# State loop of a Mamba block: the drive products of all four channel tiles in one VectorE instruction

## What was changed

GpSimd no longer multiplies drive. VectorE multiplies all four tiles in one instruction of 128 x 2048, with one semaphore in place of two. GpSimd waits until 15 scans are done before it goes on to the FFN's products.

```diff
-            for n in range(NS):
-                if n < 2:
-
-                    pool.wait_ge(a_du, pool_tiles(n))
-                pool.wait_ge(a_B[n // B_CHUNK], 16)
-                need(pool, a_scan, n - 1)
-                tiles = pool_tiles(n)
-                nc.gpsimd.tensor_tensor(drive[:, n % 2, 0:tiles], du[:, 0:tiles, :],
-                                        bc(Brow[:, n, :].unsqueeze(1), [P, tiles, S]), ALU.mult
-                                        ).then_inc(a_drive_pool, 1)
-
+            pool.wait_ge(a_scan, NS - 1)
             for t in range(F_RAW, F_SPLIT):
                 ffn_scaled(t)
                 ffn_lo(t)
...
-            def drive_rest(n):
+            def drives(n):
                 dve.wait_ge(a_B[n // B_CHUNK], 16)
-                tiles = pool_tiles(n)
-                nc.vector.tensor_tensor(drive[:, n % 2, tiles:], du[:, tiles:, :],
-                                        bc(Brow[:, n, :].unsqueeze(1), [P, ET - tiles, S]), ALU.mult
-                                        ).then_inc(a_drive_dve, 1)
+                nc.vector.tensor_tensor(drive[:, n % 2], du[:, :, :], bc(Brow[:, n, :].unsqueeze(1), [P, ET, S]), ALU.mult
+                                        ).then_inc(a_drive, 1)
...
-            drive_rest(0)
+            drives(0)
...
             for n in range(NS):
                 dve.wait_ge(a_decay, n + 1)
-                dve.wait_ge(a_drive_pool, n + 1)
-                dve.wait_ge(a_drive_dve, n + 1)
+                dve.wait_ge(a_drive, n + 1)
...
                 if n + 1 < NS:
-                    drive_rest(n + 1)
+                    drives(n + 1)
```

More of the change, by code:

```diff
@@ L33 @@
 CONVOLVED = (0, 1, 3, 2)
-def pool_tiles(n):
-    return 3 if n else 2
 FFN_ORDER = (1, 0)
@@ L293, in build @@
      a_xdps, a_xdbl, a_dt, a_abs, a_relu, a_exp, a_one, a_lost, a_rl, a_ln, a_delta, a_du, a_xdTps, a_xdT, a_relu_act, a_Bout,
-     a_decay, a_drive_pool, a_drive_dve, a_scan, a_turn, a_tap, a_y, a_ysc, a_ysum, a_gated, a_x) = (
+     a_decay, a_drive, a_scan, a_turn, a_tap, a_y, a_ysc, a_ysum, a_gated, a_x) = (
         sem("a_" + s) for s in
@@ L297, in build @@
          "xdps", "xdbl", "dt", "abs", "relu", "exp", "one", "lost", "rl", "ln", "delta", "du", "xdTps", "xdT", "relu_act",
-         "Bout", "decay", "drive_pool", "drive_dve", "scan", "turn", "tap", "y", "ysc", "ysum", "gated", "x"))
+         "Bout", "decay", "drive", "scan", "turn", "tap", "y", "ysc", "ysum", "gated", "x"))
     a_delta_pool = sem("a_delta_pool")
```

## What the kernel has to compute

```python
delta = softplus(dt_proj(dt_lo) + dt_proj_b)
A = -exp(A_log)
def step(state, xs):
    d_t, B_t, C_t, u_t = xs
    dA = exp(d_t[..., None] * A)
    state = state * dA + (d_t * u_t)[..., None] * B_t[:, None, :]
    y_t = einsum('ben,bn->be', state, C_t)
    return state, y_t
```

## The kernel as it stood

| | |
|---|---|
| time, median of 3 runs | 508.17 us (506.83 to 508.99) |
| profiled execution, its span | 505.4 us, slowest of 8 cores (496.1 to 505.4) |
| busy VectorE (DVE) | 385.4 us, 76% |
| busy TensorE (PE) | 395.5 us, 78% |
| busy GpSimd (POOL) | 269.3 us, 53% |
| busy ScalarE (ACT) | 255.2 us, 51% |
| scans, L1058, 16 | 106.9 us |
| share of the chain that ended last: scans L1058 | 18% of the span |

### Profiler output for the unedited kernel

One profiled execution on the slowest core, in us unless ns is written; L12 is line 12 of the kernel. 1 busy time (PEld: TensorE's weight loads), 2 busy tenths in 40 slices (PEclk: granted clock), 3 DMA queues, 4 the chain that ended last, 5 costly groups with the idle time before them and its releaser, 6 DMA issues.

```text
span 505.4 us, 6166 instructions; the slowest of 8 cores (496.1 to 505.4 us)
## 1 busy us (share of the span) xinstructions
PE 395.5 (78%) x2236; PEld 326.1 (65%) x2236; DVE 385.4 (76%) x466; ACT 255.2 (51%) x398; POOL 269.3 (53%) x159
## 2 busy tenths in 40 slices
PE   5785457464844489888898898988988979779997
PEld 2235345343532357777787797987987769669996
DVE  2989999999999984645767968878778764954443
ACT  3466435353544424445647657757766665243330
POOL 1747545353535711788656656686786423706540
PEclk9877777889695579999999989999999989968888
DMA  8958000000000006464216262123230003333301
GB/s 214 311 185 224 2 0 0 0 1 0 1 0 0 0 7 181 132 183 166 64 42 170 68 202 67 61 62 84 64 141 27 0 1 126 125 126 125 126 1 42
DMA packets 9103, 42.08 MB, mean 83 GB/s; under 512 B 976, under 2 KB 1104, under 8 KB 7408
## 3 DMA queue, kind: packets, MB, share of 16 engines
q1 hardware_dynamic: 9072, 41.68, 26.7%
HBM read 41.12 MB, written 0.56 MB: 82 GB/s over the span
## 4 chain that ended last, share of the span: by engine, by line
DVE 42%; PE 32%; issue 9%; POOL 7%; ACT 6%; DMA 2%; SPq 1%; DVEq 0%; ACTq 0%; POOLq 0%
DVE state L1058 18%; PE bank L374 11%; PE bank L1687 8%; POOL f_w L518 3%; PE bank L1461 3%; ACT f_w L648 3%; POOL f_raw L512 2%; DMA f_raw<-ffn_w 2%; DVE c_kms L1114 2%; DVE c_max L1186 2%; DVE c_pT L1128 2%; DVE c_kss L1110 2%; PE bank L1497 2%; PE bank L1546 2%; DVE drive L1036 1%
## 5 line engine op out<-in xcount | busy, mean ns | idle before, releaser
L1058 DVE TENSOR_TENSOR_SCAN state<-decay,drive 128x2048 f32<-128x2048 f32 x16 | 106.9, 6682 | 0.1
L556 POOL TENSOR_TENSOR drive<-du,Brow 128x1536 f32<-128x1536 f32 (+1 forms) x16 | 59.0, 3691 | 65.1 <-DVE state L1058 63.3
L1461 PE MATMUL bank<-ident,state 128*128 128x128 f32 x128 | 26.5, 374 | 60.7 <-DVE state L1058 60.7
L1461 PEld LDWEIGHTS bank<-ident,state 128*128 128x128 f32 x128 | 20.8, 191 | 71.3 <-DVE state L1058 71.3
L728 ACT ACTIVATE decay<-delta,aneg 128x511 f32<-128x511 f32 x64 | 41.1, 711 | 46.1 <-DVE state L1058 44.6
L596 POOL TENSOR_TENSOR e_w<-e_raw,e_w 128x2048 fp32r<-128x2048 f32 (+1 forms) x9 | 40.8, 4532 | 36.0 <-ACT e_w L859 36.0
L1687 PEld LDWEIGHTS bank<-e_xT,e_w 128*128 128x128 f32 x384 | 51.3, 211 | 0.9 <-issue 0.2
L1687 PE MATMUL bank<-e_xT,e_w 128*128 128x256 f32 x384 | 51.7, 299 | 0.0
L402 POOL TENSOR_TENSOR c_w<-c_raw,c_w 128x1024 fp32r<-128x1024 f32 (+1 forms) x24 | 48.7, 2031 | 0.0
L591 POOL TENSOR_SCALAR c_p<-c_p,c_rsum 128x512 f32<-128x512 f32 x32 | 22.9, 729 | 31.6 <-DVE c_rsum L1198 31.6
L1497 PE MATMUL bank<-f_xT,f_w 128*128 128x256 f32 x264 | 34.1, 286 | 6.2 <-POOL f_w L518 6.2
(11 more groups left out here) (189 smaller groups left out, 939.0 us busy)
## 6 DMA issues: line engine op xcount, KB each, us to landing
e_raw<-expert_w SPq DMA_DIRECT2D x8, 1536.0 KB, 8.2
f_raw<-ffn_w SPq DMA_DIRECT2D x11, 768.0 KB, 5.0
c_raw<-attn_w SPq DMA_DIRECT2D x16, 512.0 KB, 3.7
Brow<-B_rows SPq DMA_DIRECT2D x4, 1024.0 KB, 9.7
c_raw<-attn_w SPq DMA_DIRECT2D x8, 256.0 KB, 3.2
v_w_first<-value_w SPq DMA_DIRECT2D x1, 1536.0 KB, 17.6
state<-x_gate SPq DMA_DIRECT2D x1, 1024.0 KB, 10.6
ctxT<-ctxT SPq DMA_DIRECT2D x2, 256.0 KB, 3.6
```

The costliest lines, as they stand in the source:

```text
L556: nc.gpsimd.tensor_tensor(drive[:, n % 2, 0:tiles], du[:, 0:tiles, :], bc(Brow[:, n, :].unsqueeze(1), [P, tiles, S]), ALU.mult).then_inc(a ...
L1058: nc.vector.tensor_tensor_scan(state[:, n % 2].rearrange("p t s -> p (t s)"), decay[:, n % 2].rearrange("p t s -> p (t s)"), drive[:, n % ...
L1461: i = nc.tensor.transpose(bank[2 * (n % 2) + j][:, t * P:(t + 1) * P], state[:, n % 2, t, T + j * P:T + (j + 1) * P], ident[:, :])
```

## Expected

VectorE was taken to bound the state loop. Saving 11 us in the loop and 4 us ahead of it gave 508.2 - 15 = 493 us; predicted 493.5 us, range 490 to 498.5.

## Timing with the edit

New time over old: 0.9663, so faster.

| | before | changed |
|---|---|---|
| time, median of 4 runs | 508.58 us (506.83 to 509.79) | 491.17 us (487.79 to 493.25) |
| profiled execution, slowest core | 505.4 us | 486.0 us |
| scans, 16 | 106.9 us | 71.1 us |
| drive products on VectorE, 16 | | 36.3 us |
| GpSimd busy | 269.3 us | 207.2 us |

The changed kernel takes 0.9663 of the time before (95% interval 0.9621 to 0.9704), 17.4 us less.

A forecast was written before the change was run, and what follows sets the result against it.

The forecast's parts named there:

- That the scan makes no headway while GpSimd multiplies: State loop: VectorE's scan stands still during GpSimd's product, about 2.6 us a step of waiting, removed by the change.
- The rival, that ScalarE's writes of decay lengthen the scans, 529 us: State loop: scans stay near 7.00 us, VectorE gets fifteen times 1.67 us more, about 529 us; chance of slower 0.04.
- The head, 4 us: Ahead of the loop: three du products from 4.06 to about 2.0 us, first drive product from 4.34 to 2.33.
- The step of the loop, forecast at 7.26 us: State loop: 4.42 scan + 1.17 outside it + 1.67 for the longer VectorE product, against 8.17 us a step before.
- The about 1 us added where GpSimd's FFN multiply meets the last drive product: End of the loop: about 1 us added to the 108.9 us of fifteen steps, first scan's start to last.
- 11 were forecast: First scan's start to last: 121.0 us before, against 108.9 plus about 1 us after, 11 us saved.

## Afterwards

### Why the prediction was right, and what it mis-sized

**The main cause.** The gain comes from taking GpSimd's product out of the way of VectorE's scan. The two can't run at the same time: the scan makes no headway until GpSimd is done. In the kernel before, the product lay over 14 of the 16 scans and stretched each from 4.42 to 7.00 us, 36 us in all. Moving the product to VectorE cost 1.61 us for each state and freed 2.6. So the stretch from first scan to last fell from 121.0 to 107.6 us, 13.4 us, and the products ahead of the loop gained 4.2 us in the same way: together 17.6 us, where the medians of the whole kernel differ by 17.4. The overlap was put back alone: with GpSimd repeating its product into a buffer nobody reads, and VectorE still doing the whole drive, the scans took 6.99 us again, the step 9.75 us in place of 7.17, and the kernel 527.4 us in one run where the changed one takes about 488.

**That the scan makes no headway while GpSimd multiplies: right.** It had been read from one step of the trace, where the scan ended 4.27 us after GpSimd's product, about the length of a free scan (4.41). With the extra product it was 4.28 us. The Trainium skill says the same in "SBUF — State Buffer", section "SBUF: two separate sides": VectorE and GpSimd share a pair of ports into SBUF (the on-chip memory that holds these tiles), which one of them holds as an exclusive lock for a whole instruction, and a VectorE operation with two SBUF inputs meets that lock only against a GpSimd operation that reads SBUF. The traces agree: with GpSimd only writing zeros for 4.25 us a step, 1.55 us of it over the scan, the scan stayed at 4.42 us; VectorE's addition, one of whose inputs is in PSUM, kept its 0.74 us beside a GpSimd product; and a GpSimd product issued 0.2 us behind VectorE's ended 3.28 us after VectorE's 2.26 were over, so it had waited for them.

**The rival, that ScalarE's writes of decay lengthen the scans, 529 us: wrong.** It had a small chance. Before the change ScalarE's exponentials lay over the long scans and not over the two short ones, and after it they ended before the scan, so neither trace excluded it. With the exponentials held back until 2.1 us of them lay over each scan and GpSimd idle, scans stayed at 4.42 us and the kernel at 488.4.

**The head, 4 us: right in size.** The forecast took 4 us off the products of delta and u (du) and the first drive product, which lie ahead of the first scan. From the first du product to the first scan it was 10.8 us and is 6.6 on every core. It has two parts. With state 0 alone shared with GpSimd, the du products were again 4.05 us for three in place of 1.88, but the scan came after 7.8 us. With states 0 and 1 shared, it came after 10.9, in one run: the 4.34 us of VectorE's first drive product were a wait for GpSimd's product for the next state, not for its own.

**The step of the loop, forecast at 7.26 us: measured 7.17.** VectorE's product of 2048 columns took 2.27 us and not 2.33; the rest of the step came out 0.03 us shorter. Over fifteen steps that is 1.3 us of further gain.

**The about 1 us added where GpSimd's FFN multiply meets the last drive product: wrong in who waits.** VectorE's product was issued first, GpSimd's multiply waited behind it (3.23 us for 1.12 of work), and the cost was 0.41 us on the last scan. The forecast had put the 1 us ahead of the last scan's start, where nothing of it appeared. With the shorter step, the stretch from first scan to last fell by 13.4 us where 11 were forecast. These 2.4 us are as much as the whole miss, 491.2 us against 493.5. Part of that agreement is luck: 1.0 us, for which the forecast had no term, was lost between the last scan and the FFN, and the later stages gave some back.

**What stays open.** In the profiled runs the part from the first FFN product to the first output store took 302.9 us against 306.0, by the mean of the eight cores, though none of its instructions changed. Of the 1.0 us lost between the last scan and the FFN, no run tells where the 0.6 beyond the longer last scan come from. In the rows below (us, busy time of each engine, granted clock, DMA share, GB/s) the kernel before and the changed one are in the same stage of the mixture of experts; TensorE is busy all the time in both, at a granted clock of 0.81, a mean of its two levels (1.2 and 2.4 GHz), in the first and of 1.00, all at 2.4 GHz, in the second. In these windows six of the eight cores are at 0.81 before the change and two after it, so it varies from core to core. Whether the shorter loop has a part in it, no run tells.

```profile
460.00:480.00 20.00, 20.00 (x127) 18.85 (x126) 8.98 (x10) 8.23 (x7) 11.13 (x2) 0.81 0.42 159
```

```profile
440.00:460.00 20.00, 20.00 (x142) 18.32 (x141) 11.85 (x14) 8.06 (x7) 13.72 (x3) 1.00 0.46 159
```

### What to carry to other kernels

Where VectorE and GpSimd share an operation and both read two operands from SBUF, their times add up; the longer of the two is not the time of the pair: 512 columns cost 0.55 us more on VectorE and 1.1 us on GpSimd, and both end up on the same path. GpSimd's share pays only as far as it fits under VectorE work that does not wait for it, here an addition of 0.75 us with an input in PSUM: with one tile of four on GpSimd the step was 7.06 us, with none 7.17, with three 8.17. (The whole times of the first two can't be told apart.) GpSimd operations that read a single operand were not run. To find such a case, look for one VectorE operation of a single shape with two durations, and subtract the end of GpSimd's instruction from the end of the long one: if what is left is the short duration, the two exclude each other.

### What was not expected of the hardware

GpSimd's records contain their wait. The same 1536 columns showed 3.75 us behind a product of 0.66 us and 5.33 us behind one of 2.26; the end less the end of VectorE's product gives 3.3 us both times. Busy time of GpSimd in the page of the profile (269.3 us before) is therefore too high wherever VectorE was first, and VectorE's too: of the 106.9 us of scans before, 36 were waiting shown as busy.

GpSimd filling 128x1536 with zeros three times took 4.25 us, 1.38 us each, over a two-input VectorE product and a scan, and lengthened neither.
